# Compressed attention: query norms summed from the projected rows in PSUM, and the last value groups of the second cross-attention placed behind them

## What was changed

The squares are taken straight from PSUM. The turn keeps the length of each pair of entries, so the norm of a query is that of its projected rows before the turn. ScalarE squares bank `qn` behind its two copies, and bank `qr` once VectorE has read it; each bank is free only when ScalarE has squared it. The sums (`turned_sums`) use a new matrix `picks`, since the halves of the partitions belong to different heads; only 64 rows of the factor are now used. The `v1` halves 4 and 5 leave their places ahead of and between the units: all of pairs 4 to 7 now stand behind the scores, pair 7 even behind the first transposes of the softmax unit. The order of copies on ScalarE and VectorE follows.

```diff
-BESIDE = {1: ("v1", 5, 0), 2: ("v1", 5, 1)}
-    late += turned1(0) + turned1(1) + valued1(0) + turned1(2) + valued1(1) + turned1(3) + valued1(2)[0:2]
-    rope = []
-    for u in range(NU):
-        rope += [("qr", u), ("qp", u), ("qn", u)] + ([BESIDE[u]] if u in BESIDE else [])
-    rope += valued1(3)
+    late += turned1(0) + turned1(1) + valued1(0) + turned1(2) + valued1(1) + turned1(3)
+    rope = [(name, u) for u in range(NU) for name in ("qr", "qp", "qn")] + valued1(2) + valued1(3)
...
+            order.then(g.memset(picks[:], 0.0))
+            for i, rows in ((0, slice(0, 64)), (1, slice(64, P))):
+                g.memset(picks[rows, i, 3:4], 1.0).then_inc(const_g, 1)
+                g.memset(picks[rows, 1 - i, 19:20], 1.0).then_inc(const_g, 1)
...
+            def turned_sums(u):
+
+                wait_copied(pe, "qr", u)
+                wait_copied(pe, "qn", u)
+                if u == 0:
+                    pe.wait_ge(const_g, 7)
+                    pe.wait_ge(y_read, 4)
+                for i in range(2):
+                    for a in range(2):
+                        last = mm(ps[32 * a:32 * a + 32, scale_bank(2), 0:CN], picks[:, i, 3 - u:35 - u], SQ1[:, u % 2, i, a, :],
+                                  start=u == 0 and i == 0, stop=u == NU - 1 and i == 1, skip_group_check=True)
+                last.then_inc(q_sum, 1)
...
             transposes(3)
             turned1(3)
-            values1_pair(4)
             pe.wait_ge(xt_ready, 2)
             pe.wait_ge(d_l1, 16)
...
             pe.wait_ge(d_up, 16)
-            for u in range(NU):
+            rope_pair(0)
+            plain(0)
+            values3()
+            rope_pair(1)
+            plain(1)
+            pe.wait_ge(l_ckv, 1)
+            pe.wait_ge(l_kcp, 1)
+            pe.transpose(ps[:, 3, 0:16], ckv, ident[0:16, 0:16]).then_inc(l_ckT, 1)
+            turned_sums(0)
+            for u in range(2, NU):
                 rope_pair(u)
                 plain(u)
-                if u in BESIDE:
-                    _, p, half = BESIDE[u]
-                    values_out("v1", p, half, x1o_w, p // 2, True)
-                if u == 0:
-                    values3()
-                if u == 1:
-                    pe.wait_ge(l_ckv, 1)
-                    pe.wait_ge(l_kcp, 1)
-                    pe.transpose(ps[:, 3, 0:16], ckv, ident[0:16, 0:16]).then_inc(l_ckT, 1)
-                if u >= 1:
-                    square_sums(1, u - 1)
+                turned_sums(u - 1)
             score3(0)
+            turned_sums(NU - 1)
             score3(1)
-            square_sums(1, NU - 1)
...
-            values_out("v1", NP - 2, 0, x1o_w, (NP - 2) // 2, True)
+            values_out("v1", 4, 0, x1o_w, 2, True)
             query_scales(2)
-            values_out("v1", NP - 2, 1, x1o_w, (NP - 2) // 2, True)
-            values1_pair(NP - 1)
+            values_out("v1", 4, 1, x1o_w, 2, True)
+            values1_pair(5)
+            values1_pair(6)
...
                 last.then_inc(U3.t_done, 1)
+                if u == 0:
+                    values1_pair(7)
                 if u >= 1:
                     group_product(u - 1)
...
-                    cp = act_(qT[rows, h:h + 2, :].rearrange("p h n -> p (h n)"), ps[rows, b, :], ACT.Copy)
-                cp.then_inc(step_free[b], 1)
+                    act_(qT[rows, h:h + 2, :].rearrange("p h n -> p (h n)"), ps[rows, b, :], ACT.Copy).then_inc(plain_done, 1)
+                if u >= 2:
+                    act.wait_ge(q_sum, NU + u - 1)
+                act_(SQ1[:, u % 2, 1].rearrange("p a m -> p (a m)"), bank(b), ACT.Square).then_inc(step_free[b], 1)
+
+            def turned_squares(u):
+
+                _, b, _ = STEP_AT["qr", u]
+                act.wait_ge(rot_read, u + 1)
+                act_(SQ1[:, u % 2, 0].rearrange("p a m -> p (a m)"), bank(b), ACT.Square).then_inc(step_free[b], 1)
...
             for u in range(NU):
-                if u + 1 < NU:
-                    plain_copy(u + 1)
-                for i in (2 * u, 2 * u + 1):
-                    squares(1, i)
-                if u + 1 in BESIDE:
-                    values_copy(*BESIDE[u + 1])
-            q_scales(2, 1.0, eps6b[:, 0:1])
+                if u >= 1:
+                    plain_copy(u)
+                turned_squares(u)
+            q_scales(2, 1.0, eps6b)
...
-            for u in range(2):
-                exp3(u)
-                values_copy("v1", 6 + u, 1)
+            values_copy("v1", 4, 0)
+            values_copy("v1", 4, 1)
+            exp3(0)
+            values_copy("v1", 5, 1)
+            values_copy("v1", 6, 0)
+            exp3(1)
+            values_copy("v1", 6, 1)
+            values_copy("v1", 7, 0)
...
                 straight = tt(r3(rotA[:, u % 2, :]), r3(bank(b)), cosq, ALU.mult)
-                straight.then_inc(step_free[b], 1)
+                straight.then_inc(rot_read, 1)
...
             front3(0)
             compressed3(0)
             front3(1)
-            values_copy("v1", 6, 0)
+            values_copy("v1", 5, 0)
             back3(0)
             compressed3(1)
-            values_copy("v1", 7, 0)
+            values_copy("v1", 7, 1)
```

More of the change, by code:

```diff
@@ L77 @@
 STEPS, STEP_AT = step_order()
+LAST_V1 = {b: max((n for n in STEPS if n[0] == "v1" and STEP_AT[n][1] == b), key=STEPS.index) for b in (0, 1, 7)}
 class Order:
@@ L145, in build @@
         pick = sb("pick", [P, 64])
+        picks = sb("picks", [P, 2, 36])
         vmask8 = sb("vmask8", [P, NT, T], U8)
@@ L161, in build @@
         cks = sb("cks", [16, 4])
-        eps5, eps6, eps6b, minus128 = (sb(n, [P, 1]) for n in ("eps5", "eps6", "eps6b", "minus128"))
+        eps = sb("eps", [P, 4])
+        eps5, eps6, eps6b, minus128 = (eps[:, i:i + 1] for i in range(4))
         ps = ctx.enter_context(nc.psum_tensor("ps", [P, 8, 512], F32))
@@ L208, in build @@
         SQ = view(OT, 0, 2, 4, CN)
+        SQ1 = OT[:].rearrange("p (s i a m) -> p s i a m", s=2, i=2, a=2)
         silu_b = view(OT, 0, 2, CN)
         OTu = OT[:].rearrange("p (s t h m) -> p s t h m", s=2, t=NT, h=4)
-        rrow = view(VT[:].rearrange("p a b -> p (a b)"), 0, CN)
+        rrows = [view(VT[:].rearrange("p a b -> p (a b)"), 0, CN)] * 2 + [view(PT, 0, CN)]
         PT0, OT0 = view(PT, 0, 512), view(PT, 512, 2, P)
@@ L240, in build @@
         q_sq, q_sum, r_ln, r_row, r_T, r_rq = (sem(n) for n in ("q_sq", "q_sum", "r_ln", "r_row", "r_T", "r_rq"))
-        rope_done = sem("rope_done")
+        rope_done, plain_done, rot_read = sem("rope_done"), sem("plain_done"), sem("rot_read")
         f0_cvt, f1_cvt, f1_hi, f1_int = (sem(n) for n in ("f0_cvt", "f1_cvt", "f1_hi", "f1_int"))
@@ L349, in _ @@
             g.memset(pick[:, 32:33], 1.0).then_inc(const_g, 1)
+            order.then(g.memset(picks[:], 0.0))
+            for i, rows in ((0, slice(0, 64)), (1, slice(64, P))):
+                g.memset(picks[rows, i, 3:4], 1.0).then_inc(const_g, 1)
+                g.memset(picks[rows, 1 - i, 19:20], 1.0).then_inc(const_g, 1)
+            g.wait_ge(const_g, 7)
             g.wait_ge(d_early, 16)
@@ L491, in queries, with square_sums @@
                 last.then_inc(step_mm, 1)
[L493 to L498, removed]
+            def square_sums(u):
+                first, last_, b = ((0, 1, scale_bank(0)), (2, 3, scale_bank(1)))[u // 2]
+                pe.wait_ge(q_sq, 2 * u + 2)
                 for g in range(4):
@@ L502, in square_sums @@
                 last.then_inc(q_sum, 1)
+            def turned_sums(u):
[9 more added lines that the diff above has]
+                last.then_inc(q_sum, 1)
             def query_scales(n):
+                m = (P, P, 64)[n]
                 pe.wait_ge(r_row, n + 1)
                 for t in range(NT):
-                    last = pe.transpose(ps[:, scale_bank(n), t * P:(t + 1) * P], rrow[:, t * P:(t + 1) * P], ident)
+                    last = pe.transpose(ps[:, scale_bank(n), t * P:t * P + m], rrows[n][0:m, t * P:(t + 1) * P], ident[0:m, 0:m])
                 last.then_inc(r_T, 1)
@@ L643, in _ @@
                 if i >= 2 and i % 2 == 0:
-                    square_sums(0, i // 2 - 1)
+                    square_sums(i // 2 - 1)
                 if i == 3:
@@ L652, in _ @@
             turn_pairs(U1, 0)
-            square_sums(0, NU - 1)
+            square_sums(NU - 1)
             score1(3)
@@ L722, in score3 @@
                 pe.wait_ge(rope_done, 2 * u + 2)
-                wait_copied(pe, "qn", u)
+                pe.wait_ge(plain_done, 2 * u + 2)
                 if u == 0:
@@ L796, in group_product @@
                     pe.wait_ge(r_rq, 3)
-                    wait_copied(pe, "v1", NP - 1, 1)
+                    wait_copied(pe, *LAST_V1[7])
                 else:
@@ L834, in _ @@
                     pe.wait_ge(d_ck, 16 * CB)
-                    wait_copied(pe, "v1", NP - 2, 1)
-                    wait_copied(pe, "v1", NP - 1, 0)
+                    for b in range(2):
```

(48 more changed lines are left out.)

## What the kernel has to compute

```python
# L1 attention: 16 heads of 128, 64 tokens a sequence
q = (h @ Wq_c @ Wq_up).reshape(b, t, H, D).transpose(0, 2, 1, 3)
q = rmsnorm(apply_partial_rope(q, cos, sin), q_norm_w)      # rope turns the first 64 of 128 entries
k_sw = rmsnorm(apply_partial_rope(h @ Wk, cos, sin), k_norm_w)
v_sw = h @ Wv
ck = rmsnorm(h.reshape(b, nb, M * HID) @ W_comp, k_norm_w)  # one compressed key for 16 tokens
c_out = attend(q @ ck.T * scale, valid, sink, ck)
sw_out = attend(CAP * tanh(q @ k_sw.T * scale / CAP), causal, sink, v_sw)
y = grouped((c_out + sw_out), Wg) @ Wo
# L1 cross-attention: the values depend on the context alone
v = (vision_tokens @ Wv).reshape(B, T_vis, N_KV_HEADS, HEAD_DIM)   # then times Wo
```

## The kernel as it stood

| | |
|---|---|
| time, median of 3 runs | 267.51 us (266.3 to 267.91) |
| the profiled execution | 265.91 us, span 263.9 us on core 6, the slowest |
| spans of the cores | 260.9 to 263.9 us |
| busy TensorE, VectorE, ScalarE | 86%, 54%, 44% |
| TensorE busy, 140.0 to 151.0 us (query units) | 6.53 of 11.00 us, granted clock 1.00 |
| TensorE busy, 155.3 to 163.6 us (first softmax unit) | 4.06 of 8.30 us, granted clock 0.98 |
| TensorE busy, 171.0 to 206.0 us (rest of the attention) | 32.87 of 35.00 us, granted clock 1.00 |

### One profiled run, no edit

One profiled execution on the slowest core, in us unless ns is written; L12 is line 12 of the kernel. 1 busy time (PEld: TensorE's weight loads), 2 busy tenths in 40 slices (PEclk: granted clock), 3 DMA queues, 4 the chain that ended last, 5 costly groups with the idle time before them and its releaser, 6 DMA issues. The chain is left out here.

```text
span 263.9 us, 4469 instructions; the slowest of 8 cores (260.9 to 263.9 us)
## 1 busy us (share of the span) xinstructions
PE 227.5 (86%) x1825; PEld 165.5 (63%) x1831; DVE 142.0 (54%) x306; ACT 114.9 (44%) x213; POOL 52.1 (20%) x52
## 2 busy tenths in 40 slices
PE   3998997999998699898997585989998799978990
PEld 1544555668766456885773353768886698744990
DVE  1547767867577905565397549353523228535334
ACT  1024444452234306555356656267552443553440
POOL 1864075900000000000000000033330000486000
PEclk9999999999999989999999998699999999998885
DMA  6999910029997940000000006300000000000001
GB/s 168 273 329 350 327 41 4 0 56 353 288 305 238 350 166 0 2 0 4 0 4 1 0 2 201 129 1 0 2 0 0 0 2 2 1 2 0 0 0 40
DMA packets 3459, 24.05 MB, mean 91 GB/s; under 512 B 528, under 2 KB 1008, under 8 KB 2160
## 3 DMA queue, kind: packets, MB, share of 16 engines
q1 hardware_dynamic: 3440, 23.78, 28.0%
HBM read 23.50 MB, written 0.26 MB: 90 GB/s over the span
## 5 line engine op out<-in xcount | busy, mean ns | idle before, releaser
L908 ACT ACTIVATE S<-ps 128x512 f32<-128x512 f32 x34 | 20.1, 593 | 39.7 <-PE ps L424 13.0
L378 POOL TENSOR_TENSOR S_r<-S,S_r 128x1024 fp32r<-128x1024 f32 x4 | 9.5, 2370 | 136.0 <-ACT S_r L1135 136.0
L450 PE MATMUL ps<-S,VT 128*64 128x256 f32 x256 | 31.7, 386 | 3.3 <-DVE S L1209 1.5
L450 PEld LDWEIGHTS ps<-S,VT 128*64 128x64 f32 x256 | 16.9, 136 | 14.6 <-issue 3.4
L684 PE MATMUL ps<-HL_r,S_r 128*128 128x256 f32 x136 | 19.5, 296 | 1.6 <-ACT HL_r L1039 0.8
L684 PEld LDWEIGHTS ps<-HL_r,S_r 128*128 128x128 f32 x136 | 18.0, 205 | 2.7 <-issue 1.4
L1209 DVE COPY S<-ps 128x512 f32<-128x512 f32 x14 | 9.6, 684 | 12.8 <-PE ps L450 12.8
L546 PE MATMUL ps<-S,PT 128*64 128x256 f32 x128 | 16.5, 409 | 0.0
L997 ACT ACTIVATE OT<-S 128x512 f32<-128x512 f32 x16 | 9.5, 623 | 15.2 <-DVE S L1361 15.2
L525 PEld LDWEIGHTS ps<-S 128*64 128x64 f32 x384 | 13.0, 145 | 4.0 <-issue 4.0
L489 PE MATMUL ps<-first,S 128*128 128x256 f32 x64 | 15.0, 386 | 0.2 <-ACT first L912 0.2
(11 more groups left out here) (194 smaller groups left out, 438.2 us busy)
## 6 DMA issues: line engine op xcount, KB each, us to landing
S<-in_x_q SPq DMA_DIRECT2D x2, 2048.0 KB, 16.9
S<-in_x SPq DMA_DIRECT2D x1, 3072.0 KB, 11.8
S<-in_l_o SPq DMA_DIRECT2D x1, 3072.0 KB, 24.1
S<-in_x_o SPq DMA_DIRECT2D x2, 1024.0 KB, 17.2
S<-in_l_comp SPq DMA_DIRECT2D x1, 2048.0 KB, 11.9
S<-in_f SPq DMA_DIRECT2D x1, 2048.0 KB, 8.1
S<-in_x_k SPq DMA_DIRECT2D x2, 512.0 KB, 8.6
S<-in_x_v SPq DMA_DIRECT2D x1, 1024.0 KB, 13.5
```

The costliest lines, as they stand in the source:

```text
L378: g.tensor_tensor(x1q_lo[:, :, cut], x1q_w[:, :, cut], x1q_hi[:, :, cut].bitcast(F32), ALU.subtract).then_inc(q1_wlo, 1)
L450: last = mm(ps[64 * l:64 * l + 64, b, j * D:(j + 1) * D], x, o_w[:, 2 * p + l, :], start=True, stop=True, skip_group_check=True)
L908: act_(dst, bank(b), ACT.Copy).then_inc(step_free[b], 1)
```

## Expected

The bound was the chain through TensorE, ScalarE and VectorE, not busy time. Scores 2.3 us earlier, first weighted sum losing 2.75 us behind them: net -2 us at full clock, +0.6 with a dip; forecast 267.8 us, 265.0 to 270.6.

## Measured

New time over old: 1.022, so slower.

The change made the kernel slower: 273.69 us, the median of three comparable runs (272.07 to 274.04; a fourth took 273.52), against 267.56 us before, now the median of six; the ratio is 1.022, 95% interval 1.018 to 1.026.

What follows compares the result with a forecast made beforehand.

Steps and rivals of the forecast that it cites:

- Shorter path ahead of the scores: From transposed tokens through the query units: path 1.8 us shorter, units about 4.4 us instead of 4.9, scores scaled 2.3 us earlier.
- Later Tanh: Behind the scores on ScalarE: two value copies and the table load precede Tanh, starting 2.4 us after first scaling, not 0.8.
- First weighted sum 10.6 us behind the scaling: Compressed attention: pair 7's matmuls and copies come first, so the sum starts 10.6 us after scaling, not 7.8; loss 2.75 us.
- By the second unit most of this is caught up: Behind the first weighted sum: at full clock most of the 2.75 us loss is regained, net -2 us.
- a net loss of only 0.6 us: Behind the scores: if the low clock stays, late pieces don't catch up, net +0.6 us.
- one stretch of low clock on the weighted sums: TensorE's clock dip, granted 0.56 before, was expected to stay at similar length; eight matmuls then take 3.78 us, not 1.99.
- The way to a slower kernel: One clock dip among the query units, another on the weighted sums: 3 us more, 271.2 us; slower by over 1%: 0.22.
- +0.6: Net loss in us for the whole change if the clock dip stays and late pieces don't catch up.
- +3: Extra us if one clock dip falls among the query units and another on the weighted sums.
- -2: Net gain in us for the whole change if the clock is full and most of the loss is caught up.
- 265.3: Time in us if denser work behind the scores keeps the clock up; faster by over 1%: 0.17.

## Afterwards

### Why the prediction was wrong

The prediction was 267.8 us with a range of 265.0 to 270.6; measured were 273.69 us, 2.2% slower than before. The main cause: the changed order put the last value step of the cross-attention behind the first softmax transposes. That step releases the load of the last feed-forward's weights, and ScalarE waits for this load ahead of a copy that TensorE needs. Moving only that wait on ScalarE one unit later brought the ratio to before from 1.022 to 0.996, about 7 us. The prediction had no term for it.

- **Shorter path ahead of the scores, forecast 2.3 us: right, on most cores even too small.** The first projection started right behind the transposes, and the query units took 4.26 us where 4.4 were forecast and 4.9 had been. On the eight cores the first scaling of scores came 1.3 to 4.8 us earlier, about 3.1 us in the middle.
- **Later Tanh, forecast 2.4 us behind the scaling: right.** It starts 2.52 us behind it; ScalarE copies two value halves and only then loads its table. These are the rows of ScalarE on core 1 after the change:

```profile
152.28 0.60 ACT L928 ACTIVATE S<-ps 128x512 f32<-128x512 f32 x1 [0.68 <-PE ps L457]
152.89 1.28 ACT L1126 ACT_TABLE_LOAD   x1
154.19 0.63 ACT L1126 ACTIVATE E<-E 128x512 f32<-128x512 f32 x1
```

- **First weighted sum 10.6 us behind the scaling: right only where the clock stayed full.** It was 10.9 us on cores 1, 3 and 6. On the other five it was 12.3 to 13.5 us, because the matmuls of value pair 7, which now stand ahead of it, ran partly or wholly at half clock (core 2: 3.68 us for 16 matmuls, 1.95 us on core 1).
- **"By the second unit most of this is caught up" (at full clock), and at low clock a net loss of only 0.6 us: this step failed.** I followed TensorE, VectorE and ScalarE from value step to copy, and left out the queue of loads, which waits for the same steps; the wait for the load was put at nothing. The trace before showed the traffic (118 GB/s from 155.3 to 163.6 us, 162 GB/s in the stretch behind), and the program has the wait for the last `v1` step just ahead of the load. With the load issued at 161.8 to 166.9 us and 8.8 to 12.0 us to land, the data came at 170.5 to 176.9 us; ScalarE wanted them 1.0 to 4.3 us earlier. Adding some 10 us for the landing to my own time of the last value step, as an estimate from these traces, would have shown the collision.
- **The clock: half right.** I forecast one stretch of low clock on the weighted sums, as before. There were more. One fell on pair 7's matmuls, ahead of the first sum, on five of eight cores; another followed the wait for the load. TensorE idled 5.74 us on core 2, and then had a granted clock of 0.50 in a stretch where it works without a gap: 3.3 us more from the second weighted sum to the third transposes. Before, the low clock lay at the first weighted sum. What it costs there is seen in the changed kernel with pair 7 ahead of the transposes: from the first sum to the second one core took 11.61 us at low clock and another 8.90 us at full clock, 2.7 us more. The Trainium skill, page "TensorE: Matmul & The Clock Gate", section "HAM oscillation — how this bites in real kernels", tells the same order of events, a wait for a DMA and then matmuls on a throttled clock; the trace agrees, only that here TensorE waits for the DMA through ScalarE. With ScalarE's wait one unit later, core 2 ran at a granted 1.00 from 171 to 184 us.
- **The way to a slower kernel that I gave (one dip among the query units, another on the sums, 271.2 us)** is in part what core 4 shows: granted 0.50 from 137 to 147 us, 0.50 again on pair 7's matmuls and behind the load's wait of 2.29 us, and 270.3 us of span. In an eight-core time the slowest core counts, so a stretch that loses its clock on one core of eight can cost the whole. Low clock among idle query units is also seen in the kernel with only the values moved behind the scores (granted 0.64 and 0.50 there, 278.75 us). (From 267.5 us the terms +0.6 and +3 give 271.1 us, and -2 gives 265.5; the prediction's 271.2 and 265.3 are off by a trifle.)

Why did so little remain once the wait was gone, 0.4% (interval 0.1 to 0.6%) where a full clock was to give 2 us? The clock was not full. With ScalarE's wait one unit later, seven of eight cores still ran pair 7's matmuls partly or wholly at half clock, and the slowest core also had a granted 0.50 from 137 to 147 us, among the query units. On that core the second weighted sum started at 175.6 us, no earlier than on the slowest core before (175.2); on the other seven it started at 171.3 to 174.8 us.

The two halves of the change each fail alone. The values alone behind the scores took 278.75 us: TensorE idles in the query units, the clock falls there, and the load is late besides. The norms alone took 272.4 us in one comparable run: value halves between the units wait for banks that the squares now free (2.26 us each on core 1). That the two together avoid each other's cost is a reading of these traces; which of them gives what remains was not separated.

### What to carry to other kernels

A step that is moved later also moves every load that waits for it: list who counts on its semaphore, the queues of loads among them, and add the time to landing before calling a slot free. An engine that runs its instructions in order should take a wait for distant data only behind the work that another engine needs at once; here one such move was worth 7 us, with the load issued no earlier. And an idle stretch that is made longer can cost twice, once as a wait and once as a lower clock behind it: here 5.74 us without work were followed by 3.3 us lost at half clock.

### What the runs showed of the hardware

- With the change, after 5.74 us of idle time the granted clock of TensorE was 0.50 from 178 to 184 us on core 2, and eight matmuls took 3.78 us instead of 1.99. On core 1, idle for 2.52 us before the same sum, those took 1.99, but the stretch from 172 to 178 us as a whole had only 0.73.
- The same idle time did not always end at the same clock. TensorE stood 3.11 us ahead of the second transposes on core 1 and on core 2 in one execution; the 16 matmuls behind them took 1.95 us on core 1 and 3.68 us on core 2, where the granted clock was 0.50 from 158 to 163 us. What separates the two is not shown.
- The load of 2 MB and its tail took 8.8 us to land on core 1 and 12.0 us on core 2 in the same execution with the change (issued 161.77 and 163.64 us, the wait over at 170.5 and 175.6).
- The table load on ScalarE took 1.28 us (at 152.89 us on core 1) and Tanh began 0.02 us after its end, at 154.19. The Trainium skill, page "ScalarE: Activation LUTs", section "What ACT_TABLE_LOAD costs", has the same 1.28 us and adds a drain of 1.38 us; the trace shows no such time behind the load, and 0.01 us ahead of it.
